# Two layers' output bias moved from TensorE into VectorE's weighing of the experts

## Chip, cores and metric

One core of a Trainium2 chip runs one launch of the kernel. The metric is the device time of a run in microseconds, as the median over runs.

## What is computed

Four layers work on x of shape (8, 128, 128). Each adds a mixture of experts on top of its own input stage. Layers 1 and 2 matter here:

```python
# layer 1: GRU over time, then 2 of 8 experts for each token
h = gelu(einsum('bsd,edf->bsef', x, W1) + b1)
all_out = einsum('bsef,efd->bsed', h, W2) + b2
out = sum(take(all_out, indices) * softmax(top2 gates))
# layer 2: a conditioned projection, then 2 of 8 experts for each token
for e in range(8):
    hdn = gelu(flat @ w1[e] + b1[e])
    out = out + (hdn @ w2[e] + b2[e]) * comb[:, e:e + 1]
```

So for each token the output bias enters as the sum over the experts e of comb[token, e] * b2[e]. Layer 0 has a router and two expert stages of its own, and layer 3 a plain recurrence (tanh) and 12 experts with three routings.

## The kernel before

Time is cut into four chunks of 32 steps; a chunk holds N = 256 tokens, as two tiles of 128. Features lie on the partitions in layers 1 and 2, tokens in the free dimension. The work of layers 0 to 2 is an order written out by hand, `UNITS`: C and F are units of layer 0, A those of layer 1, B those of layer 2. A layer has 16 units per chunk (`LU`), two per expert. In slot n every engine does the work of `UNITS[n]` and the later steps of units some slots back. TensorE makes the projections of unit n (`project`, bank U) and the down products of unit n - 2 (`down_layer`, bank Y); ScalarE makes the gelu between them. Layer 0 and the slots before unit A0 of chunk 0 (`A_START`) come first; then units A and B alternate by chunks; the last four units of a B chunk stand behind the next A chunk. Layer 3 follows when all slots are done.

The GRU of layer 1 runs one step in each slot, from layer 0's later slots up to chunk 3 of A. Its loop goes TensorE (gates, ZR and HH), ScalarE (tanh, `zr_s`), VectorE (`rh`), TensorE (HH), ScalarE (`cand_keep`), VectorE (a scan into `h_gru`), with GpSimd making `blend` and `keep` beside it. From chunk 3 of A on (`C3`) layer 3's recurrence takes its place, two steps in a slot, on TensorE and ScalarE alone.

The experts' sums: a set of one or two experts (`SETS`: 2, 2, 2, 1, 1) fills a bank Y with 256 columns each. VectorE's `weigh` multiplies the set with the routing weights of its tokens, which lie broadcast over the partitions, into `product`; `add_first` and `add_second` add its halves to `x1`. `weigh` then frees Y for TensorE. `ADDS` says how many slots after the set's last unit each step stands: for the first set (unit 3) 5, 6 and 7 slots.

The routing weights: VectorE makes them in slots 0 to 4 of a chunk (`routing`), four slots after A0 or B0 it has `mix` and turns it (`mix_turned`). SyncE stores that to DRAM (`dmix`) and loads it back, broadcast, into free room (`mix_places`); `weigh` waits for the load (`mix_loaded`).

The output bias: five slots after A0 or B0, VectorE splits `mix` into a rounded part and its rest (`split_weights`) and turns them into `combT_a` or `combT_b` (`turn_weights`). Seven slots after (`BIAS_LAG`), TensorE makes one product of 128x128 by 256 (`layer_bias`) into a bank M, and VectorE adds it to `x1` (`add_bias`). The bias rows come in 24 small loads on SyncE's queue; GpSimd splits them in eight operations between the GRU's steps 12 to 19 (`b2_part`). Banks M0 and M1 are handed out in the order of the list `X`.

At the end of these layers SyncE loads layer 3's routing weights (`l3_bc`, from `dw1`); VectorE scales layer 3's input with them (`l3_scale_first`), ScalarE rounds the result, and GpSimd or VectorE takes the rest of the rounding (`scaled_low`, `l3_low_first`), between the last weighs of layer 2.

Of the kernel before, what the change touches and what calls it, by code (L numbers as in the profile page):

```python
# [5 lines left out]
F32 = mybir.dt.float32  # L6
# [5 lines left out]
P = 128  # L12
# [58 lines left out]
BIAS_LAG = 7  # L71
# [44 lines left out]
B2_STEP = 12  # L116
# [81 lines left out]
def adaln_ffn_program(nc, a, out):  # L198
    with ExitStack() as ctx:
# [20 lines left out]
        b2 = [sb(f"l{l}_b2", [P, D], F32R) for l in (1, 2)]  # L220
# [81 lines left out]
        with ExitStack() as early:  # L302
# [7 lines left out]
            b1_in = sb("b1_in", [2 * E * Q, P], scope=early)  # L310
# [38 lines left out]
        comb_turned = sb("comb_turned", [P, TILES, 32])  # L349
# [8 lines left out]
        combT_a = sb("combT_a", [P, N], F32R)  # L358
        combT_b = sb("combT_b", [P, N], F32R)
        mix_parts = sb("mix_parts", [P, TILES, 32], F32R)  # L360
# [31 lines left out]
        def mix_loads(l, c, group):  # L392
# [33 lines left out]
        pair_ready, gru_scaled, b2_ready = sem("pair_ready"), sem("gru_scaled"), sem("b2_ready")  # L426
# [8 lines left out]
        combT_ready = sem("combT_ready")  # L435
# [32 lines left out]
            (b1_in[E * Q:, :], a["L2_ffn_b1"].rearrange("e (q p) -> (e q) p", p=P)),  # L468
# [16 lines left out]
        def b2_raw(l, part, parts=1):  # L485

            return l3_up_turned[:, l, part * D:(part + parts) * D]
# [18 lines left out]
        def _(sp):  # L506
# [12 lines left out]
            sp.wait_ge(zeros, 5)  # L519
# [99 lines left out]
        def _(pool):  # L619
# [4 lines left out]
            for t in (cond_pair[:, :], b2_raw(0, 0, 2), b2_raw(1, 0, 2), l3_b2[:, :]):  # L624
                pool.memset(t, 0.0).then_inc(zeros, 1)
            pool.memset(mix_parts[:, :, :].bitcast(F32), 0.0).then_inc(zeros, 1)
# [43 lines left out]
            pool.wait_ge(zeros, 6)  # L670
# [19 lines left out]
            def b2_part(l, part):  # L690

                if (l, part) == (0, 0):
                    pool.wait_ge(ld_bias, 16 * len(bias_loads))
                rounded = [b2_raw(l, 2 + side).bitcast(F32R) for side in range(2)]
                if part < 2:
# [1322 lines left out]
```

## Time and profile before

| | us |
|---|---|
| median of 3 runs | 579.36 |
| lowest, highest | 575.62, 579.48 |
| the profiled execution | 579.01 |
| its span, first to last instruction | 577.1 |

The profiled execution's own time is 1.91 us above its span. TensorE's granted clock is 1.0 of full speed in it. Busy time of the engines in the span: TensorE 551.0 us, VectorE 327.4, ScalarE 268.4, GpSimd 129.2. A busy share counts what an engine has running, not whether anyone waits for it; the rows below are read for who waits for whom.

### The profile page before, as it was taken

How to read it: one execution, taken by the hardware profiler on the slowest of the kernel's cores; microseconds unless marked ns; L12 is line 12 of the kernel's file. 1: busy time of each engine (PE TensorE's matmuls, PEld its weight loads, DVE VectorE, ACT ScalarE, POOL GpSimd, SP SyncE). 2: the span in 40 equal slices, each digit the busy share in tenths (PEclk: the TensorE clock that was granted, in tenths of full speed). 3: DMA queues.
4: the chain of work that ended last, by engine and by line, in shares of the span. 5: the costliest groups of instructions: out<-in, count | busy, mean ns of one | idle time of the engine just before them, and what ended most of it. 6: DMA issues, size and time to landing. Idle time of an engine off the chain costs nothing.

```text
span 577.1 us, 25574 instructions
## 1 busy us (share of the span) xinstructions
PE 551.0 (95%) x11090; PEld 411.9 (71%) x11090; DVE 327.4 (57%) x1050; ACT 268.4 (47%) x939; POOL 129.2 (22%) x460
## 2 busy tenths in 40 slices
PE   8989888799999999999999999999999999999997
PEld 8877556466777655666566666575599899898996
DVE  2784645656345355465554673588695763766414
ACT  2354653465565455555565566767523323311110
POOL 3220233222222122222322210000402401402410
PEclk9999999999999999999999999999999999999999
DMA  9491689600200202002020025243202003002000
GB/s 251 80 290 41 199 124 104 58 5 5 77 5 5 76 7 75 5 10 70 7 74 5 15 65 128 62 112 103 85 2 111 5 6 111 6 15 104 7 1 9
DMA packets 61688, 36.35 MB, mean 63 GB/s; under 512 B 30168, under 2 KB 57352, under 8 KB 61064
## 3 DMA queue, kind: packets, MB, share of 16 engines
q1 hardware_dynamic: 59168, 33.94, 23.9%
q8 instruction: 87, 1.43, 1.1%
q10 hardware_dynamic: 2408, 0.78, 0.7%
q14 instruction: 25, 0.20, 0.1%
HBM read 34.06 MB, written 0.64 MB: 60 GB/s over the span
## 4 chain that ended last, share of the span: by engine, by line
PE 73%; DVE 12%; DMA 5%; issue 4%; ACT 3%; SPq 1%; POOL 1%; DVEq 0%; POOLq 0%
PE Y L1572 30%; PE U L1572 30%; PE HH L1572 6%; PE ZR L1572 4%; PE M L1572 3%; DMA l_bc<-dmix 2%; DVE acc_a L963 2%; DMA l_bc<-dw 2%; SPq L552 1%; DMA dmix<-mix_turned 1%; DVE x L955 1%; DVE cmp_a L955 1%; DVE rh L963 1%; DVE product L955 1%; DVE cmp_b L955 1%
## 5 line engine op out<-in xcount | busy, mean ns | idle before, releaser
L1572 PE MATMUL U<-l_x,l_up 128*32 128x256 f32 x2048 | 137.8, 380 | 0.4 <-ACT gated L804 0.3
L804 ACT ACTIVATE gated<-U,b1T 128x256 f32<-128x256 f32 x256 | 106.5, 472 | 0.0
L686 POOL TENSOR_SCALAR blend<-zr_s 128x8 f32<-128x8 f32 x128 | 27.7, 217 | 217.8 <-ACT zr_s L778 217.8
L1572 PEld LDWEIGHTS U<-l_x,l_up 128*32 128x32 f32 x2048 | 60.8, 111 | 20.2 <-issue 1.0
L1047 DVE TENSOR_TENSOR_SCAN h_gru<-blend,cand_keep 128x16 f32<-128x16 f32 x128 | 25.1, 196 | 81.1 <-ACT cand_keep L782 65.9
L786 ACT ACTIVATE h<-ZR,rnn_b 128x8 f32<-128x8 f32 x128 | 34.2, 267 | 75.5 <-PE ZR L1572 75.5
L1572 PE MATMUL Y<-gated,l_dn 128*32 128x256 f32 x1024 | 68.7, 380 | 0.5 <-DVE product L955 0.5
L782 ACT ACTIVATE cand_keep<-HH 128x8 f32<-128x8 f32 x128 | 22.8, 178 | 95.1 <-PE HH L1572 95.0
L1572 PEld LDWEIGHTS HH<-rh,gru_u 128*32 128x32 f32 x1024 | 27.9, 108 | 45.1 <-DVE rh L963 38.2
L1572 PE MATMUL U<-scaled_hi,l_up_hi 128*128 128x256 f32 x192 | 57.5, 299 | 0.0
L1572 PE MATMUL U<-scaled_lo,l_up_hi 128*128 128x256 f32 x192 | 54.2, 282 | 0.0
L1572 PE MATMUL U<-scaled_hi,l_up_lo 128*128 128x256 f32 x192 | 54.1, 282 | 0.0
L1572 PEld LDWEIGHTS ZR<-h,rnn_w 128*32 128x32 f32 (+1 forms) x640 | 37.9, 125 | 17.4 <-ACT h L786 6.8
L963 DVE SCALAR_TENSOR_TENSOR acc_a<-Y,mix,acc_a 128x128 f32<-128x128 f32 x96 | 33.7, 351 | 24.3 <-PE Y L1572 21.8
L1572 PEld LDWEIGHTS HH<-h_gru,gru_u 128*32 128x32 f32 x1024 | 32.5, 108 | 20.2 <-DVE h_gru L1047 11.6
L963 DVE SCALAR_TENSOR_TENSOR rh<-zr_s,h_gru 128x8 f32<-128x8 f32 x128 | 21.0, 164 | 40.1 <-ACT zr_s L778 16.0
L1572 PE MATMUL HH<-rh,gru_u 128*32 128x8 f32 x1024 | 33.2, 181 | 9.8 <-DVE rh L963 8.8
L1572 PEld LDWEIGHTS Y<-gated,l_dn 128*32 128x32 f32 x1024 | 32.1, 111 | 11.5 <-ACT gated L804 1.3
L1572 PE MATMUL Y<-l_dn_hi,hid_hi 128*128 128x512 f32 (+1 forms) x100 | 39.8, 400 | 0.2 <-DVE acc_a L963 0.2
L1572 PE MATMUL Y<-l_dn_lo,hid_hi 128*128 128x512 f32 (+1 forms) x100 | 38.1, 383 | 0.0
L1572 PEld LDWEIGHTS U<-scaled_hi,l_up_lo 128*128 128x128 f32 x192 | 36.8, 192 | 0.1
L1572 PEld LDWEIGHTS U<-scaled_hi,l_up_hi 128*128 128x128 f32 x192 | 36.6, 190 | 0.1
(275 smaller groups left out, 1142.9 us busy)
## 6 DMA issues: line engine op xcount, KB each, us to landing
l_bc<-dw SPq DMA_DIRECT2D x4, 1536.0 KB, 6.5
stage<-L_ffn_W_dram SPq DMA_DIRECT2D x4, 768.0 KB, 8.3
w_raw<-L_ffn_W_dram SPq DMA_DIRECT2D x12, 256.0 KB, 3.2
l_bc<-dmix SPq DMA_DIRECT2D x9, 256.0 KB, 4.0
l_bc<-dmix SPq DMA_DIRECT2D x3, 768.0 KB, 6.9
l_up<-L_ffn_W_dram SPq DMA_DIRECT2D x4, 512.0 KB, 6.0
l_up<-L_ffn_w_dram SPq DMA_DIRECT2D x4, 512.0 KB, 3.6
l_dn<-L_ffn_w_dram SPq DMA_DIRECT2D x4, 512.0 KB, 4.5
```

Source lines behind the costliest of these rows:

```text
L552: sp.dma_start(dmix[done - 1, :, :, at(b * 32, 32)].rearrange("i e t -> (i e) t"), mix_turned[at(b * 32, TILES * E), :]).then_inc(mix_stor ...
L686: nc.gpsimd.tensor_scalar(z_part, zr_s[:, 0, :], 0.5, 0.5, ALU.mult, ALU.add)
L782: nc.scalar.activation(cand, HH[:, at(N + step % CT * B, B)], ACT.Tanh).then_inc(gru_cand, 1)
L786: nc.scalar.activation(h3[:, at((step + 1) * B, B)], ZR[:, at(step % CT * B, B)], ACT.Tanh, bias=rnn_b[:, 0:1]).then_inc(rnn_h, 1)
L804: last = nc.scalar.activation(gated[:, n % 4, h * N:(h + 1) * N], U[n % 2][:, h * N:(h + 1) * N], ACT.Gelu, bias=b1T[:, col:col + 1])
L955: return v.tensor_tensor(out=out, in0=in0, in1=in1, op=op)
L963: return v.scalar_tensor_tensor(out=out, in0=in0, scalar=scalar, in1=in1, op0=op0, op1=op1)
L1047: v.tensor_tensor_scan(out=h_gru[:, at(step % CT * 2 * B, 2 * B)], data0=blend[:, :], data1=cand_keep[:, :], initial=0.0, op0=ALU.mult, op ...
L1572: return nc.tensor.matmul(out, lhsT, rhs, start=start, stop=stop, skip_group_check=shared)
```

## The change

The output bias b2 of layers 1 and 2 is turned once, together with b1, into columns `b2T` with one value per feature, that is per partition. `weigh` then works one expert an operation: it takes the expert's 256 columns of Y, adds that expert's column of `b2T` and multiplies by the routing weights, in one `scalar_tensor_tensor`. A set of two experts takes two operations. `layer_bias`, `add_bias`, `split_weights`, the turning of the split weights, `b2_part`, their tiles, semaphores and loads are gone. The b2 rows come in two more small loads on ScalarE's queue. The wait for the bias loads, of which layer 3's four stay, moves to layer 3's first sums. The list `X` loses eight entries.

```diff
-BIAS_LAG = 7
...
-        ("c", 4, ("C", 5)), ("f", 4, ("F", 5)), ("logits", 5, ("C", 5)), ("sum0", BIAS_LAG, ("A", 0)),
-        ("sum1", BIAS_LAG, ("B", 0))) if unit(n - lag)[:2] == place]
+        ("c", 4, ("C", 5)), ("f", 4, ("F", 5)), ("logits", 5, ("C", 5))) if unit(n - lag)[:2] == place]
...
-            b1_in = sb("b1_in", [2 * E * Q, P], scope=early)
+            b1_in = sb("b1_in", [2 * E * Q + 2 * E, P], scope=early)
...
-            (b1_in[E * Q:, :], a["L2_ffn_b1"].rearrange("e (q p) -> (e q) p", p=P)),
+            (b1_in[at(E * Q, E * Q), :], a["L2_ffn_b1"].rearrange("e (q p) -> (e q) p", p=P)),
+            (b1_in[at(2 * E * Q, E), :], a["L1_ffn_b2"]),
+            (b1_in[at(2 * E * Q + E, E), :], a["L2_ffn_b2"]),
...
-        bias_loads = [(b2_raw(l, part // 2)[at(32 * b + part * E, E), :], a[f"L{l + 1}_ffn_b2"])
-                      for l in range(2) for b in range(P // 32) for part in range(3)]
-        bias_loads += [(l3_b2[at(32 * b, E3), :], a["L3_ffn_b2"]) for b in range(P // 32)]
+        bias_loads = [(l3_b2[at(32 * b, E3), :], a["L3_ffn_b2"]) for b in range(P // 32)]
...
-            sp.wait_ge(zeros, 5)
+            sp.wait_ge(zeros, 2)
...
             for step in range(T):
                 gru_keep_of(step)
-                if B2_STEP <= step < B2_STEP + 8:
-                    b2_part((step - B2_STEP) // 4, (step - B2_STEP) % 4)
...
                     nc.scalar.activation(b1T[:, :], m[:, 0:2 * E * Q], ACT.Copy)
+                    nc.scalar.activation(b2T[:, :], m[:, at(2 * E * Q, 2 * E)], ACT.Copy)
...
                 dve.wait_ge(y_full, j + 1)
-                by_expert = [t[:, cols].rearrange("p (e i t) -> p e i t", i=TILES, t=P) for t in (product, Y[j % 2])]
-                tt(by_expert[0], by_expert[1], mix_of(l, k, first, SET_EXPERTS[i]), ALU.mult).then_inc(y_free, 1)
+                for e in range(SET_EXPERTS[i]):
+                    by_tile = [t[:, at(e * N, N)].rearrange("p (i t) -> p i t", i=TILES) for t in (product, Y[j % 2])]
+                    last = stt(by_tile[0], by_tile[1], b2T[:, at(l * E + first + e, 1)],
+                               mix_of(l, k, first + e, 1)[:, 0, :, :], ALU.add, ALU.mult)
+                last.then_inc(y_free, 1)
                 dve.wait_ge(y_free, j + 1)
...
-            def add_bias(n):
-
-                for l, stream in enumerate("AB"):
-                    if unit(n - BIAS_LAG)[:2] == (stream, 0):
-                        k = unit(n - BIAS_LAG)[2]
-                        x = chunk_of(x1, k)
-                        tt(x, x, taken(f"sum{l}", k)[:, 0:N], ALU.add).then_inc(m_free, 1)
-                        dve.wait_ge(m_free, m_of(f"sum{l}", k) + 1)
...
-                        if back == 5:
-                            split_weights(l, k)
-                            turn_weights(mix_parts[:, :, :].bitcast(F32), comb_turned, (combT_a, combT_b)[l]).then_inc(combT_ready, 1)
...
-                tmm(m[:, 0:2 * E * Q], b1_in[:, :], ident[0:2 * E * Q, 0:2 * E * Q])
+                tmm(m[:, 0:2 * E * Q + 2 * E], b1_in[:, :], ident[0:2 * E * Q + 2 * E, 0:2 * E * Q + 2 * E])
...
-                        tmm(m[:, 0:N], b2[l][:, :].bitcast(F32), (combT_a, combT_b)[l][:, :].bitcast(F32)).then_inc(m_full, 1)
...
+                if c == 0:
+                    pe.wait_ge(ld_bias, 16 * len(bias_loads))
```

## Rows read from the trace of the kernel before

**Rows 1.** Busy time by stage: from:to us, length, busy (instructions) per engine, clock, DMA.
```profile
125.80:196.60 70.80, 69.31 (x2063) 49.10 (x2057) 33.16 (x147) 40.90 (x166) 18.23 (x96) 1.00 0.11 34
339.50:377.00 37.50, 37.47 (x968) 23.06 (x964) 21.45 (x55) 24.91 (x83) 0.00 (x0) 1.00 0.31 81
```

**Rows 2.** VectorE's timeline, a slot of layer 1: start, us, operation [idle before, releaser].
```profile
153.62 0.19 DVE L1047 TENSOR_TENSOR_SCAN h_gru<-blend,cand_keep 128x16 f32<-128x16 f32 x1 [0.79 <-ACT cand_keep L782]
...
154.58 0.17 DVE L963 SCALAR_TENSOR_TENSOR rh<-zr_s,h_gru 128x8 f32<-128x8 f32 x1 [0.18 <-ACT zr_s L778]
155.54 0.19 DVE L1047 TENSOR_TENSOR_SCAN h_gru<-blend,cand_keep 128x16 f32<-128x16 f32 x1 [0.79 <-ACT cand_keep L782]
```

**Rows 3.** VectorE's timeline, layer 2, chunk 0, bias slot and next.
```profile
187.33 0.19 DVE L1047 TENSOR_TENSOR_SCAN h_gru<-blend,cand_keep 128x16 f32<-128x16 f32 x1 [0.85 <-ACT cand_keep L782]
...
189.68 0.19 DVE L1047 TENSOR_TENSOR_SCAN h_gru<-blend,cand_keep 128x16 f32<-128x16 f32 x1 [0.79 <-ACT cand_keep L782]
191.28 0.69 DVE L955 TENSOR_TENSOR product<-Y,l_bc 128x512 f32<-128x512 f32 x1 [1.41 <-DMA l_bc<-dmix]
192.01 0.17 DVE L963 SCALAR_TENSOR_TENSOR rh<-zr_s,h_gru 128x8 f32<-128x8 f32 x1
192.76 0.19 DVE L1047 TENSOR_TENSOR_SCAN h_gru<-blend,cand_keep 128x16 f32<-128x16 f32 x1 [0.58 <-ACT cand_keep L782]
```

**Rows 4.** Groups by form: busy us, mean ns of one, idle before.
```profile
L963 DVE SCALAR_TENSOR_TENSOR acc_a<-Y,mix,acc_a 128x128 f32<-128x128 f32 x96 | 33.7, 351 | 24.3 <-PE Y L1572 21.8
...
L955 DVE TENSOR_TENSOR product<-Y,l_bc 128x512 f32<-128x512 f32 x15 | 10.3, 687 | 5.0 <-PE Y L1572 2.6 <-DMA l_bc<-dmix 2.2
...
L955 DVE TENSOR_TENSOR product<-Y,l_weighted 128x256 f32<-128x256 f32 x6 | 2.5, 421 | 0.1
```

**Rows 5.** VectorE's timeline, two accumulates of layer 0 in a row.
```profile
129.31 0.60 DVE L963 SCALAR_TENSOR_TENSOR acc_b<-Y,comb_b,acc_b 128x128 f32<-128x128 f32 x2
```

**Rows 6.** VectorE's timeline, first weighs of layer 1, chunks 0 and 2.
```profile
147.98 0.67 DVE L955 TENSOR_TENSOR product<-Y,x 128x512 f32<-128x512 f32 x1
...
290.99 0.69 DVE L955 TENSOR_TENSOR product<-Y,l_bc 128x512 f32<-128x512 f32 x1 [0.28 <-DMA l_bc<-dmix]
291.88 0.17 DVE L963 SCALAR_TENSOR_TENSOR rh<-zr_s,h_gru 128x8 f32<-128x8 f32 x1 [0.21 <-ACT zr_s L778]
```

**Rows 7.** SyncE's queue: the load behind the weigh at 147.98.
```profile
144.26 0.38 SPq L562 DMA_DIRECT2D x<-dmix  x1
```

**Rows 8.** DMA issues, the same load: size, us from issue to landing.
```profile
x<-dmix SPq DMA_DIRECT2D x1, 256.0 KB, 3.4
```

**Rows 9.** VectorE's timeline, a weigh behind the next chunk's routing.
```profile
206.47 0.69 DVE L955 TENSOR_TENSOR product<-Y,l_bc 128x512 f32<-128x512 f32 x1
207.19 0.17 DVE L963 SCALAR_TENSOR_TENSOR rh<-zr_s,h_gru 128x8 f32<-128x8 f32 x1
```

**Rows 10.** VectorE's timeline towards the end of layer 2.
```profile
378.84 0.42 DVE L955 TENSOR_TENSOR z1m_c<-M,rank_mask 128x256 f32<-128x256 f32 x1 [1.39 <-PE M L1572]
...
408.98 0.69 DVE L955 TENSOR_TENSOR l_weighted<-l_bc,l_in 128x512 f32<-128x512 f32 x1
409.59 1.50 DVE L955 TENSOR_TENSOR x<-x,product 128x256 f32<-128x256 f32 x1
```

**Rows 11.** The chain that ended last, 378 to 432 us: start, us, what.
```profile
398.88 8.67 DMA l_bc<-dw
```

**Rows 12.** TensorE's timeline behind it.
```profile
414.64 1.95 PE L1572 MATMUL Y<-gated,l_dn 128*32 128x256 f32 x32 [0.52 <-DVE product L955]
```

**Rows 13.** GpSimd's timeline at the same place.
```profile
409.08 1.72 POOL L717 TENSOR_TENSOR scaled_lo<-l_weighted,scaled_hi 128x512 fp32r<-128x512 f32 x1 [69.79 <-ACT scaled_hi L843]
```

**Rows 14.** GpSimd's timeline, the last of its bias operations.
```profile
97.36 0.46 POOL L700 TENSOR_TENSOR l_b<-l_up_turned 128x128 fp32r<-128x128 f32 x1
```

**Rows 15.** VectorE's timeline, the scan beside it.
```profile
97.51 0.36 DVE L1047 TENSOR_TENSOR_SCAN h_gru<-blend,cand_keep 128x16 f32<-128x16 f32 x1 [0.75 <-POOL cand_keep L688]
```

**Rows 16.** ScalarE's timeline, the first sigmoid.
```profile
15.91 0.26 ACT L754 ACTIVATE sig_a<-score 128x64 f32<-128x64 f32 x1 [1.64 <-DVE score L955]
```

More of the change, by code:

```diff
@@ L219, in adaln_ffn_program @@
         rnn_b = sb("rnn_b", [D, 1])
-        b2 = [sb(f"l{l}_b2", [P, D], F32R) for l in (1, 2)]
+        b2T = sb("b2T", [P, 2 * E])
         gate_w = sb("gate_w", [P, 2, E])
@@ L425, in adaln_ffn_program @@
         l1_split, z_scaled, pre_full, l2_gelu = sem("l1_split"), sem("z_scaled"), sem("pre_full"), sem("l2_gelu")
-        pair_ready, gru_scaled, b2_ready = sem("pair_ready"), sem("gru_scaled"), sem("b2_ready")
+        pair_ready, gru_scaled = sem("pair_ready"), sem("gru_scaled")
         w1_turned, w1_hi, w1_split, w2_hi = sem("w1_turned"), sem("w1_hi"), sem("w1_split"), sem("w2_hi")
@@ L623, in _ @@
                                base=0, pattern=[[-1, P]], channel_multiplier=1).then_inc(ident_made, 1)
-            for t in (cond_pair[:, :], b2_raw(0, 0, 2), b2_raw(1, 0, 2), l3_b2[:, :]):
+            for t in (cond_pair[:, :], l3_b2[:, :]):
                 pool.memset(t, 0.0).then_inc(zeros, 1)
-            pool.memset(mix_parts[:, :, :].bitcast(F32), 0.0).then_inc(zeros, 1)
             own(pool.memset(rank_mask[:, :], 1.0 / (D * R)))
@@ L669, in _ @@
             pool.wait_ge(m_free, m_of("mid", 1) + 1)
-            pool.wait_ge(zeros, 6)
+            pool.wait_ge(zeros, 3)
             own(nc.gpsimd.tensor_tensor(out=pair_bias[:, 3 * D:], in0=pair_bias[:, 3 * D:], in1=cond_pair[:, :], op=ALU.add))
@@ L688, in gru_keep_of @@
                 nc.gpsimd.tensor_tensor(out=keep, in0=zh[:, :], in1=h, op=ALU.mult).then_inc(gru_keep, 1)
[L690 to L695, printed above, removed]
-                    own(nc.gpsimd.tensor_copy(rounded[part], b2_raw(l, part)))
-                if part == 2:
-                    own(nc.gpsimd.tensor_tensor(out=b2_raw(l, 1), in0=b2_raw(l, 1), in1=rounded[1].bitcast(F32), op=ALU.subtract))
-                if part == 3:
-                    nc.gpsimd.tensor_tensor(out=b2[l][:, :], in0=rounded[0].bitcast(F32), in1=b2_raw(l, 1), op=ALU.add).then_inc(b2_ready, 1)
             for step in range(T):
                 gru_keep_of(step)
-                if B2_STEP <= step < B2_STEP + 8:
-                    b2_part((step - B2_STEP) // 4, (step - B2_STEP) % 4)
             pool.wait_ge(y_full, DOWNS.index(AT["F", 5, CHUNKS - 1]) + 1)
@@ L1330, in layer_sums @@
                     v.tensor_copy(l2_x[:, :], l2_in[:, :]).then_inc(m_free, 1)
-            def split_weights(l, k):
-                dve.wait_ge(comb_ready, routed(l, k))
-                exact = grp(mix, TILES, E)
-                parts = mix_parts[:, :, :].rearrange("p i (s e) -> p i s e", e=E)
-                if (l, k) == (0, 0):
-                    dve.wait_ge(zeros, 5)
-                own(v.tensor_copy(parts[:, :, 0:3:2, :], exact.unsqueeze(2).to_broadcast([P, TILES, 2, E])))
-                own(tt(parts[:, :, 1, :], exact, parts[:, :, 0, :], ALU.subtract))
             def turn_weights(weights, turned, on_groups):
@@ L1359, in routing @@
                 for l, stream in enumerate("AB"):
-                    for back in (0, 1, 2, 3, 4, 5):
+                    for back in (0, 1, 2, 3, 4):
                         if unit(n - back)[:2] != (stream, 0):
@@ L1846, in sums_l0 @@
                     last.then_inc(m_full, 1)
-            def layer_bias(n):
-                for l, stream in enumerate("AB"):
-                    if unit(n - BIAS_LAG)[:2] == (stream, 0):
-                        k = unit(n - BIAS_LAG)[2]
-                        m = bank(f"sum{l}", k)
-                        pe.wait_ge(combT_ready, 2 * k + l + 1)
-                        if k == 0:
-                            pe.wait_ge(b2_ready, l + 1)
-                        if (l, k) == (0, 0):
-                            pe.wait_ge(ld_bias, 16 * len(bias_loads))
-                        tmm(m[:, 0:N], b2[l][:, :].bitcast(F32), (combT_a, combT_b)[l][:, :].bitcast(F32)).then_inc(m_full, 1)
             def l2_pre(n):
@@ L1930, in _ @@
                 sums_l0(n)
-                layer_bias(n)
                 l2_pre(n)
```

11 lines of the change are left out of this document (removed).

## The prediction

> **What bounds the kernel now.** I first read the stages. In the layer stage TensorE is busy 69.31 of 70.80 us, and 37.47 of 37.50 us where the second recurrence has taken over from the first [rows 1]. A busy share says that TensorE is full. It does not say that every product on it is paid for, because in this stage a slot is also closed by a loop through three engines: VectorE's scan makes the state, TensorE makes the gates, ScalarE the tanh, VectorE the reset product `rh`, TensorE and ScalarE the candidate, and VectorE scans again. So the second view is VectorE's timeline, with the scans as the slots' ticks. A slot in which nothing is late lasts 155.54 - 153.62 = 1.92 us. In it `rh` waits for ScalarE, and the scan comes 0.96 us after it, because the candidate's product stands behind a projection on TensorE [rows 2]. A slot that holds a bias product lasts 189.68 - 187.33 = 2.35 us, so the product costs 0.43 us there [rows 3]. Where VectorE is late, `rh` starts right behind its work and the scan follows 0.75 us after it (192.01 to 192.76 [rows 3]); the slot is then as long as VectorE makes it. From the plain slot, `rh` can be up to 1.92 - 0.75 = 1.17 us behind the scan before that costs time, and a weigh takes 0.67 of it [rows 6]; 0.50 us are left for its start, the gaps and a longer weigh.
>
> The third view is what ended VectorE's idle time. In the slot right behind the bias product, the first weigh of layer 2 waited 1.41 us for a transfer, the routing weights that come back from DRAM [rows 3]. This is the place that decides, since the product that goes away stands in front of that wait.
>
> **What goes.** Eight bias products, one per chunk and layer, at 0.43 us: 3.44 us if all of it were path. Also VectorE's splits and their turning (four short operations, in slots without a weigh) and eight sums of 256 columns. Those sums stand in the slots that the product had lengthened, so they were hidden, and they give nothing of their own.
>
> **What comes.** Each of the 24 weighs of two experts becomes two operations of 256 columns with a per-partition scalar; the 16 single ones take the scalar form. No row shows this shape. The nearest is the accumulate from PSUM with such a scalar, 351 ns for 128 columns; the plain products are 421 ns for 256 and 687 ns for 512, so a column costs (687 - 421)/256 = 1.04 ns, and 256 columns with the scalar cost 351 + 128 x 1.04 = 484 ns [rows 4]. Two accumulates in a row last 0.60 us together, where their group's mean is about 0.35 us each, so the second starts about 0.09 us before the first ends [rows 5]. A pair is 2 x 484 - 90 = 878 ns, 0.19 us above 0.69. The lower bound is no price for the scalar, 2 x 421 - 90 = 0.75 us, 0.06 above; the upper one is no overlap and a gap, 2 x 484 + 40 = 1.01 us, 0.32 above. I take 0.19, from the row of the same form. A single one is 0.06 longer (0 to 0.10).
>
> The Trainium skill, page "VectorE: DVE Perf Modes", section "The DRAIN you can't avoid", says that the next operation waits until the pipe has emptied, and its "Rules for kernel authors" ask for few operations; this speaks against the split. By that rule the pair would cost the upper bound; [rows 5] show two operations overlapping, so here I side with the row.
>
> **Layer 2, chunks 0 to 2.** In chunk 0 the weigh starts at 191.28, when the transfer has landed, and `rh` follows at once, at 192.01 [rows 3]. The transfer starts from routing work four slots earlier, before anything that the change removes, so it lands at the same time. Taking 0.43 us of TensorE away in front of it only lengthens the wait; the weigh then ends 0.19 later, and so does the slot. Chunks 1 and 2 have the same pattern, with shorter waits. I count all three as +0.19: +0.57.
>
> **Layer 1, chunks 0 to 2.** In chunk 0 the weigh starts at 147.98 [rows 6]. Its transfer was issued at 144.26 and takes 3.4 us: 147.66 [rows 7, 8]. With the product gone VectorE could start at 147.98 - 0.43 = 147.55, so the transfer now decides, at about 147.70. The pair ends at 148.58 and `rh` starts at 148.61, 1.17 us behind a scan at 147.44: just within what the slot allows, so the whole 0.43 is gained: -0.43. In chunk 2 the weigh already starts on the landing at 290.99, and `rh` waited for ScalarE until 291.88 [rows 6]; the pair ends at 291.87, so the slot ends where it did: 0. Chunk 1 I put between them, at -0.25. Together -0.68.
>
> **Slots that VectorE closes.** When layer 2's third weigh meets the next chunk's routing, `rh` starts as soon as the weigh is done (206.47 + 0.69, then 207.19 [rows 9]). There are two such slots with the recurrence, chunks 0 and 1: +0.38. Four single weighs of layer 2 meet the next routing in the same way: +0.24. The other weighs of the stage lie in the room of their slots.
>
> **The last chunk.** Layer 1's product of chunk 3 lies where TensorE is full and VectorE has 1.39 us of idle time in front of the next thing that it takes from TensorE [rows 10]; it gives its 0.43. From there VectorE is busy without a pause up to the routing weights, with two single weighs on the way, +0.12, so layer 3's weights are ordered 0.31 earlier. Layer 2's last product gives nothing: behind it the chain passes through that transfer, 8.67 us, and on through VectorE to a weigh for which TensorE waited until 414.64 [rows 11, 12]. Two pairs are on that stretch: +0.38. There is a second price. The sum at 409.59 took 1.50 us, while GpSimd ran from 409.08 to 410.80 [rows 10, 13]; an operation of its width takes 0.42 [rows 4]. So a VectorE operation that starts behind GpSimd's waits for it. The first longer pair moves the next scaling from 408.98 to 409.17, past GpSimd's start [rows 10, 13], so that the scaling waits in place of the sum, and GpSimd's second operation comes later as well. Between nothing and one more such wait of 1.0, I take +0.25. Stage end: -0.31 + 0.38 + 0.25 = +0.32.
>
> The Trainium skill, page "SBUF — State Buffer", section "Who interferes with whom", says that a VectorE operation with two SBUF inputs and a GpSimd operation that reads SBUF block each other, the one that starts first going first. It would let the new weighs pass GpSimd, as one of their inputs is PSUM, and make the scalings wait; the held sum [rows 10, 13] agrees with it.
>
> **The small parts.** GpSimd's eight operations that split the bias rows go. One of them lay under a scan, which took 0.36 us and not 0.19 as elsewhere [rows 2, 14, 15]; four scans at most are hit, so -0.6 to 0, and I take -0.3. The bias rows now come by two more issues on ScalarE's queue ahead of the first sigmoid. At some 0.4 us an issue [rows 7] that is 0.8 us; what hides it is ScalarE's wait of 1.64 us there [rows 16], and without that cover it would cost 0.8 us. SyncE loses 24 issues of some 0.4 us; behind them stand the weights of layer 1, which then load earlier and are not waited for. Its first wait on the zeroed tiles, and GpSimd's queue, get shorter. The 16 more columns of one transpose and ScalarE's one small copy more are hundredths. No wait is added but one on four small loads, long landed, in layer 3; the matmul there and its bank stand behind it. For the freed bank turns I find no later owner that waits.
>
> **The sum**, against the profiled execution's 579.01 us (0.35 below the median of the runs, 579.36): 0.57 - 0.68 + 0.62 + 0.32 - 0.30 = +0.53, so 579.5 us. The gain is there on TensorE and is spent on waiting for the weights.
>
> **Rivals.**
> One: TensorE's time is paid in full. For it speaks that TensorE is full nearly everywhere [rows 1]; it decides if the routing weights land about half a microsecond earlier than in this profile. Against it stands a wait on the landing in the very next slot [rows 3, 6]. It would give 579.0 - 3.44 - 0.30 = 575.3 us.
> Two, slower: the pair costs its upper bound and the lock on GpSimd takes a whole operation more. The first means +0.13 at the seven places where a pair is on the path, +0.9; the second +0.75 at the end of the stage. This gives 579.5 + 1.65 = 581.2 us. It decides as soon as the scaling starts after GpSimd does, by 0.1 us; for it speaks the 1.50 us sum [rows 10]; against it, that the sum which now follows the held scaling may then pass freely.
> Three: the change of timing in the first 50 us (loads that start earlier) moves stalls of the earlier stage one way or the other. The runs of the kernel before lie 3.9 us apart without any change, so I count 2 us each way, around 577.5 or 581.5.
>
> **How the numbers follow.** Forecast (the transfer takes the product's place) 0.54, rival one 0.16, two 0.10, three 0.06, and 0.14 for something that I have not seen, over 5.8 us either way. A measurement here tells about 1% from no change, 5.8 us. None of the cases that I have worked out reaches that; the unseen 0.14 I split into 0.08 faster and 0.06 slower. The range goes from rival one, 575.2, to rival two with 0.6 more, for GpSimd's term at zero and a part of the issues unhidden, 581.8.
>
> **What would show it.** Right: no products of turned weights on TensorE; weigh operations of 0.45 to 0.5 us in pairs of 0.85 to 0.9; the waits of the first weigh for the routing weights grow from 1.4 to about 1.8 us in chunk 0 of layer 2, and appear in chunks where there were none; the slot with the product falls from 2.35 to 1.92 and the next one grows; layer 3's weights ordered about 0.3 us earlier, TensorE resuming later behind them. Wrong: the first weighs do not wait and the stage from 126 to 340 us is 2 us shorter; or a single 256-column operation takes over 0.55 us; or the last stretch grows by more than 1 us.

## The result and the profile after

The kernel after takes 573.62 us in the median, the kernel before 579.48 in the same rounds; the ratio is 0.9946, with a 95% interval from 0.9924 to 0.9967. The ratio and its interval leave out the slow runs of both kernels; the medians are of all 19 runs each, and their quotient is 0.990. The forecast was 579.5 us, in a range from 575.2 to 581.8. The time lies below that range. The profiled execution after took 571.74 us with a span of 570.0, against 579.01 and 577.1 before: 7.1 us of span between two executions, more than the ratio says, since the one after is the shortest of its kernel.

I cut both spans where VectorE's scans of the GRU give a tick that both kernels have: the first scan, the 32nd (the GRU's chunk 0 is done; the layer stage begins) and the 128th (the GRU ends). The three stretches of after, by stage (from:to us, length, busy time and instructions of TensorE, weight loads, VectorE, ScalarE and GpSimd, clock, DMA share, GB/s):

```profile
52.00:116.89 64.89, 58.80 (x2015) 39.85 (x2010) 39.74 (x172) 36.34 (x140) 18.06 (x96) 1.00 0.52 112
116.89:332.47 215.58, 206.96 (x5856) 133.87 (x5849) 107.12 (x430) 121.26 (x503) 56.69 (x290) 1.00 0.11 33
332.47:570.00 237.53, 230.91 (x2856) 188.59 (x2848) 143.71 (x324) 89.41 (x262) 39.60 (x31) 1.00 0.17 53
```

The same three of before:

```profile
52.00:125.80 73.80, 61.56 (x2041) 41.38 (x2043) 40.72 (x174) 36.26 (x140) 20.60 (x104) 1.00 0.66 103
125.80:339.30 213.50, 209.01 (x5904) 137.76 (x5898) 111.22 (x444) 121.34 (x503) 56.85 (x290) 1.00 0.11 34
339.30:577.10 237.80, 232.22 (x2872) 190.24 (x2864) 143.88 (x326) 89.39 (x262) 39.89 (x30) 1.00 0.17 53
```

The first stretch got 8.9 us shorter, the layer stage 2.1 us longer, the rest 0.3 shorter. So the time came from a stretch in which the change takes nothing off TensorE, and the stage in which it takes eight products away became longer.

In that first stretch of before, TensorE stands three times with nothing to wait for that the trace names. From its timeline (start, length, operation, idle time ahead of it and what ended that):

```profile
81.71 0.40 PE L1572 MATMUL U<-h,l_up 128*32 128x256 f32 x1 [1.86 <-issue]
...
90.90 0.41 PE L1572 MATMUL U<-h,l_up 128*32 128x256 f32 x2 [1.25 <-issue]
...
111.31 0.42 PE L1572 MATMUL U<-l_in,l0f_up 128*32 128x256 f32 x4 [2.92 <-issue]
```

With the smaller ones that is 6.8 us of waits on "issue" in the whole first stretch; after has none there. In the same 38 us SyncE's four loads of layer 3's first weights run, in pieces of 128 bytes. The queues from 74 to 112 us, before (packets, MB, share of 16 engines' time; q1 carries the loads, the queue called "instruction" the engines' own programs):

```profile
DMA packets 25688, 3.79 MB, mean 100 GB/s; under 512 B 24656, under 2 KB 25680, under 8 KB 25680
...
q1 hardware_dynamic: 25680, 3.67, 92.0%
q8 instruction: 7, 0.11, 1.6%
```

And after:

```profile
DMA packets 25108, 3.55 MB, mean 93 GB/s; under 512 B 24656, under 2 KB 25096, under 8 KB 25096
...
q1 hardware_dynamic: 25096, 3.37, 55.2%
q8 instruction: 10, 0.16, 1.9%
```

The same pieces take 92.0% of the engines' time in one kernel and 55.2% in the other (by these shares and counts 22 and 13 ns a packet on average), and in the kernel where they are slow only 7 blocks of instructions come in (16 KB each, 0.11 MB by 7) where 10 come in the other. The waits on "issue" fit these blocks: three of the blocks in before begin to arrive at 78.6, 87.8 and 108.2 us, and TensorE goes on at 81.71, 90.90 and 111.31, each time 3.1 us later. The Trainium skill, page "Runtime: NRT & Kernel Launch", section "Instruction fetch mechanics", says that an engine fetches its program in blocks of 16 KB by a transfer queue of its own and that the step from one block to the next is mostly hidden; the size agrees with these rows, the second part does not hold here, with 6.8 us of stalls.

The layer stage did what the prediction described. Where [rows 3] show the slot with the product and the next one, after has:

```profile
178.24 0.19 DVE L1021 TENSOR_TENSOR_SCAN h_gru<-blend,cand_keep 128x16 f32<-128x16 f32 x1 [0.85 <-ACT cand_keep L756]
...
180.15 0.19 DVE L1021 TENSOR_TENSOR_SCAN h_gru<-blend,cand_keep 128x16 f32<-128x16 f32 x1 [0.85 <-ACT cand_keep L756]
182.09 0.88 DVE L937 SCALAR_TENSOR_TENSOR product<-Y,b2T,l_bc 128x256 f32<-128x256 f32 x2 [1.75 <-DMA l_bc<-dmix]
183.01 0.17 DVE L937 SCALAR_TENSOR_TENSOR rh<-zr_s,h_gru 128x8 f32<-128x8 f32 x1
183.75 0.19 DVE L1021 TENSOR_TENSOR_SCAN h_gru<-blend,cand_keep 128x16 f32<-128x16 f32 x1 [0.58 <-ACT cand_keep L756]
```

The slot falls from 2.35 to 1.91 us, the next grows from 3.08 to 3.60, the wait for the routing weights from 1.41 to 1.75. Over the whole layer stage VectorE's weighs wait for those weights 5.5 us in five places, where it was 2.2 us in three (total, times, longest; after, then before):

```profile
DVE product L937 <- DMA l_bc<-dmix: 5.5, 5, 1.7
```
```profile
DVE product L955 <- DMA l_bc<-dmix: 2.2, 3, 1.4
```

### The profile page after: what moved, and what is told of

It is laid out like the page before. It is cut to its first block, busy times and chain, and to the rows that moved or that the text cites. A ratio compares the mean times of both kernels' runs of the same rounds, so it can differ in the third digit from the quotient of the medians.

```text
span 570.0 us, 25387 instructions
## 1 busy us (share of the span) xinstructions
PE 543.9 (95%) x11026; PEld 403.6 (71%) x11026; DVE 322.5 (57%) x1034; ACT 268.5 (47%) x940; POOL 125.6 (22%) x449
## 3 DMA queue, kind: packets, MB, share of 16 engines
q8 instruction: 86, 1.41, 1.1%
## 4 chain that ended last, share of the span: by engine, by line
PE 69%; DVE 12%; issue 6%; DMA 5%; ACT 4%; POOL 2%; SPq 1%; ACTq 1%; DVEq 0%; POOLq 0%
PE Y L1524 28%; PE U L1524 28%; PE HH L1524 6%; PE ZR L1524 4%; DMA l_bc<-dmix 3%; PE M L1524 3%; DVE acc_a L937 2%; DMA dmix<-mix_turned 2%; DVE product L937 1%; DVE rh L937 1%; DVE cmp_a L929 1%; SPq L540 1%; ACTq L720 1%; DVE h_gru L1021 1%; ACT cand_keep L756 1%
## 5 line engine op out<-in xcount | busy, mean ns | idle before, releaser
L1524 PE MATMUL U<-l_x,l_up 128*32 128x256 f32 x2048 | 136.1, 380 | 0.1
L1524 PEld LDWEIGHTS U<-l_x,l_up 128*32 128x32 f32 x2048 | 59.5, 111 | 20.0 <-ACT gated L778 1.0
L760 ACT ACTIVATE h<-ZR,rnn_b 128x8 f32<-128x8 f32 x128 | 34.2, 267 | 75.3 <-PE ZR L1524 75.3
L1524 PE MATMUL HH<-rh,gru_u 128*32 128x8 f32 x1024 | 31.8, 180 | 14.3 <-DVE rh L937 13.2
```

Of the source, the lines that this page charges most:

```text
L760: nc.scalar.activation(h3[:, at((step + 1) * B, B)], ZR[:, at(step % CT * B, B)], ACT.Tanh, bias=rnn_b[:, 0:1]).then_inc(rnn_h, 1)
L1524: return nc.tensor.matmul(out, lhsT, rhs, start=start, stop=stop, skip_group_check=shared)
```

## The experiments

Two things had to be found: what made the first stretch shorter, and why the layer stage became longer. The table has all kernels; "off" is how many bytes the tile that the four loads fill begins behind a multiple of 128 (from the compiled program's table of tiles), "early" the time from the first to the 32nd scan, "layers" from the 32nd to the 128th, both of the profiled execution.

| kernel | off | median us | ratio to before (95%) | early | layers |
|---|---|---|---|---|---|
| before | 64 | 579.48 | | 69.46 | 213.50 |
| before, again | 64 | 578.99 | 0.999 (0.995 to 1.003) | 73.08 | 212.36 |
| before, bias loads late | 64 | 580.65 | 1.005 (1.002 to 1.008) | 74.73 | 212.06 |
| before, 64 bytes in | 0 | 571.25 | 0.992 (0.989 to 0.995) | 62.88 | 213.81 |
| before, first weights alone | 0 | 572.31 | 0.991 (0.988 to 0.995) | 62.40 | 212.63 |
| before, first weights by 32 | 96 | 578.37 | 0.998 (0.995 to 1.002) | | |
| after | 0 | 573.62 | 0.995 (0.992 to 0.997) | 62.22 | 215.58 |
| after, again | 0 | 574.72 | 0.991 (0.987 to 0.994) | 64.09 | 215.07 |
| after, bias loads back | 0 | 572.22 | 0.991 (0.988 to 0.995) | 62.50 | 214.85 |
| after, loads and split back | 0 | 572.37 | 0.989 (0.985 to 0.993) | 63.16 | 215.81 |
| after, 64 bytes in | 64 | 580.60 | 1.007 (1.002 to 1.012) | 68.06 | 214.26 |
| after, first weights twice | 0 | 576.40 | 0.996 (0.993 to 1.000) | 65.48 | 215.52 |
| after, one weigh a pair, no bias | 0 | 570.55 | 0.991 (0.987 to 0.994) | 63.90 | 214.43 |
| before, 64 bytes in, no product | 0 | 571.99 | 0.988 (0.983 to 0.992) | 63.48 | 213.29 |
| before, 64 bytes in, one store | 0 | 570.20 | 0.984 (0.980 to 0.988) | 64.81 | 212.97 |
| after, one store | 0 | 568.03 | 0.980 (0.976 to 0.984) | 63.13 | 211.24 |

(The kernel moved by 32 bytes has no stretches here, as the profile is of the longest of its twelve executions.)

**Is it the kernel or the execution?** The kernel before, unchanged:

> The kernel before, unchanged: is the stretch from 76 to 111 us, where TensorE stood three times for its own instructions (1.86, 1.25 and 2.92 us, ended by nothing that the trace names) while the four loads of layer 3's first weights took 5.7 to 6.9 us each, a property of the kernel or of one execution? Theory K (the kernel's order of loads makes it): the stalls come again at about the same steps, 12, 16 and 25, 5 to 6 us in sum, and the ratio to the kernel before is 1.000. Theory C (chance of the execution): the four loads take 5.1 to 6.0 us each as in the trace of after, the three stalls are gone, and the profiled execution takes about 573 us, 6 less. The late rise of TensorE's speed (256-column products of 260 ns until 9.9 us, against 5.8 us in after) is told apart in the same way.

The kernel: TensorE's waits on "issue" came to 8.4 us, q1's share to 93.2%, and the early part was even longer. Its waits of 3.52 and 2.91 us, too, end 3.0 us after a block begins to arrive (87.3 and 108.7, then 90.26 and 111.72). What was chance is the first 54 us: the first scan came at 54.11 us here and at 56.34 in the first profile of before, and it lies between 53.56 and 56.34 over all these kernels, so 1.67 us of the 8.9 are that. (Where it is late, TensorE is slow for longer at the start: four products of 256 columns take 1.91 us at 8.15 in before, and 1.03 us at 6.79 in after.)

The profile of this repeat shows a second price of the stalls. TensorE stood from 86.74 to 90.26; the stretches around it, in the columns of the stages above:

```profile
84.00:88.00 4.00, 2.74 (x99) 1.80 (x87) 2.99 (x11) 0.72 (x5) 1.76 (x8) 1.00 1.43 104
88.00:92.00 4.00, 1.74 (x50) 1.37 (x51) 0.77 (x3) 0.62 (x2) 0.00 (x0) 0.89 0.02 4
92.00:96.00 4.00, 4.00 (x111) 2.73 (x107) 1.30 (x7) 1.45 (x8) 1.56 (x8) 0.69 0.11 18
```

TensorE's granted clock falls from 1.00 to 0.89 and 0.69, that is, for a part of these 8 us it is at the lower of its two levels, 1.2 in place of 2.4 GHz; behind the stall that ends at 111.72 it falls to 0.63 in the same way. The first profile of before has the stalls and no such fall. Of the 86 executions of before that count in the ratios of these experiments (with the repeat), 64 show a mean granted clock of 0.997 or less and take 578.8 us on average; the other 22, at 0.999 or 1.000, take 575.3. Of the 24 of the two kernels below that move before's loaded tile to a multiple of 128, 22 are at 0.999 or 1.000. So a part of what the place of the tile costs is paid through the clock: some 2.6 us of before's mean (3.5 us in 64 of 86), if longer stalls in the same executions have no share in it, which the times don't tell.

**Loads or GpSimd?** Three kernels put back, or moved, what the change takes from SyncE and GpSimd:

```
# before, bias loads late
-            for dst, src in bias_loads:
+            for dst, src in bias_loads[24:]:
                 sp.dma_start(dst, src).then_inc(ld_bias, 16)
...
+            for dst, src in bias_loads[:24]:     # behind layer 2's weights
+                sp.dma_start(dst, src).then_inc(ld_bias, 16)
# after, bias loads back; the next kernel has GpSimd's two clearings and b2_part, too
+        bias_loads = [(b2_raw(l, part // 2)[at(32 * b + part * E, E), :], a[f"L{l + 1}_ffn_b2"])
+                      for l in range(2) for b in range(P // 32) for part in range(3)]
```

> Before, with the 24 small loads of the bias rows moved on SyncE's queue from ahead of layer 1's weights to behind layer 2's weights; everything else, the products and GpSimd's eight operations too, as before. Theory Q (the 24 issues ahead of the weights are the cause, by the times at which the large loads run): the weights of layer 1 are ordered about 7 us earlier, as in after, and the time falls by most of what after gained in the early stage, 5 to 8 us, below after's time because the layer stage keeps its products: 570 to 574 us. Theory G (GpSimd's split, which still stands here): no change, 579. Theory C: no change within 0.5% against the kernel before in the same rounds, whatever the single profile shows.

> After, with the 24 small loads put back at their old place on SyncE's queue, into a tile that is free by then; nobody computes with them. Theory Q: layer 1's weights are ordered about 7 us later again and the early stage is as in before: 578 to 581 us, ratio 1.000 or 1 to 2 us above before, because the layer stage is 2.1 us longer in after. Theory G: stays at after's time, 573 to 574, ratio 0.994. Theory C: ratio 0.994 to 1.000 with the profile taking one form or the other.

> After, with the 24 small loads, GpSimd's two clearings of their tile and its eight split operations of steps 12 to 19 all put back; only the products, VectorE's splits and sums are gone and the weighs are after's. So the early stage is that of before and the layer stage that of after. If the gain is all early and the layer stage lost 2.1 us, as a comparison of the two traces step by step says: 580 to 582 us, ratio 1.002 to 1.006. If the gain is from TensorE's eight products (rival one of the prediction): 575 to 576, ratio 0.994. Against the run with the loads alone the difference is GpSimd's: theory G says 4 us or more, theory Q at most 0.6.

All three theories that I had then fell. With the loads late, before got no faster (580.65); with all of it put back, after stayed where it was (572.22 and 572.37), and its loads stayed quick (q1 at 54.5 and 56.4%). What the kernels of one family share, and the other's lack, is where their tiles lie. The tiles stand one behind the other in the order of the code. The change takes two rows of 512 bytes a partition out ahead of the large tiles and puts one of 64 in: 960 bytes, seven and a half times 128. The loaded tile begins at byte 43840 in before, 64 behind a multiple of 128, so each 128-byte piece lies across such a multiple; in after it begins at 42880, which is one. In the kernel with everything put back it begins at 43904: one as well.

**The place of the tiles.** Three kernels, with nothing changed but unused bytes:

```
# 64 bytes in: the same line in before (behind the bias rows) and in after (behind b2T)
+        sb("pad", [P, 16])
# first weights alone, in before
+        sb("pad", [P, 16])
         with ExitStack() as raw:
             stage = sb("stage", [P, E3 * F], scope=raw)
...
         l3_up = (l3_up_hi, sb("l3_up_lo", [P, E3, F], F32R))
+        sb("pad_after", [P, 16])
```

> Before, with an unused tile of 64 bytes a partition set in ahead of the large tiles, and nothing else. In before, the tile that the four loads of layer 3's weights fill begins at byte 43840 of a partition, 64 bytes behind a multiple of 128, as do all the large tiles; in after it begins at 42880, a multiple of 128. Those loads write pieces of 128 bytes. Theory A (the place: a 128-byte piece that lies across a multiple of 128 costs more): with the pad the tile begins at 43904, a multiple of 128; the four loads take 5.1 to 6.0 us as in after, TensorE's three waits for its own instructions vanish, and since the layer stage keeps before's products and single weighs, this kernel beats after by the 2 to 3 us that after lost there: 569.5 to 571.5 us, ratio about 0.985. Theory W (after's shorter instruction streams make the gain, wherever the tiles lie): no change, 578 to 579, ratio 1.000.

> After, with an unused tile of 64 bytes a partition ahead of the large tiles, which puts them 64 bytes behind a multiple of 128, as in before. Theory A: the slow loads and TensorE's waits come back, and the layer stage is 2 to 3 us longer than before's: 580 to 582 us, ratio 1.003 to 1.006; this is then the price of the change itself, at an equal place of the tiles. Theory W: as after, 573.5, ratio 0.994.

> Before, with 64 unused bytes ahead of the two tiles through which layer 3's first weights go (the loaded one and the turned one, and what later takes their place) and 64 more behind them, so that these alone move to a multiple of 128 and all other tiles stay 64 bytes off. If the four loads are the whole of it: as the kernel with one pad, 569.5 to 571.5, ratio 0.985. If other loads (weights of the layers, routing weights) or the engines gain too from the place: between that and 578.6, by what those give.

64 unused bytes make before 0.8% faster (1.5% was expected of the place) and after slower than before. Moving only the loaded tile (and those that share its room) does as much as moving all. The queues between 74 and 112 us and TensorE's waits on "issue" (total, times, longest) in before with 64 bytes in:

```profile
q1 hardware_dynamic: 25213, 3.43, 56.1%
```
```profile
PE Y L1573 <- issue: 0.6, 1, 0.6
```

in before with the first weights alone moved:

```profile
q1 hardware_dynamic: 24720, 3.18, 53.6%
```
```profile
PE ZR L1574 <- issue: 0.4, 1, 0.4
```

and in after with 64 bytes in:

```profile
q1 hardware_dynamic: 25361, 3.51, 91.7%
```
```profile
PE U L1525 <- issue: 3.8, 3, 1.9
PE Y L1525 <- issue: 1.1, 2, 0.8
PE ZR L1525 <- issue: 0.8, 1, 0.8
```

So the gain is that of the place. At an equal place 64 bytes off, the change costs time: after with 64 bytes in is 0.7% (0.2 to 1.2) above before. The size is less certain than that interval: the medians of all their runs differ by 0.5%, and both kernels scatter over some 10 us.

**How far the rule goes.** Two more kernels:

```
# before, first weights by 32: the two pads are [P, 8] and [P, 24]
# after, first weights twice
+                for t in (stage[:, :], l3_up_turned[:, :, :].rearrange("p e f -> p (e f)")):
+                    sp.dma_start(t[at(b * 32, 32), :].rearrange("p (j d) -> p j d", d=32),
                                  a["L3_ffn_W1"]...[:, :, at(b * 32, 32)]).then_inc(ld_w1, 16)
```

> As the kernel before with layer 3's first weights alone moved (which took 572.3 us, ratio 0.991), but by 32 bytes and not by 64: the loaded tile begins at byte 43872, 96 behind a multiple of 128, so that each 128-byte piece still lies across such a multiple, with 32 bytes on one side. Theory A1 (a piece across a multiple of 128 costs, wherever it is cut): the four loads take 6 to 7 us each and TensorE waits for its instructions, 578 to 580 us, ratio 1.000. Theory A2 (only the place 64 bytes off is bad): 572, ratio 0.991. If a cut off the 64-byte marks is worse still: above 580.

> After, with each of the four loads of layer 3's first weights ordered a second time right behind the first, into a tile that is free by then, at a multiple of 128 bytes too; nobody reads the copies. The transfer engines are then busy with 128-byte pieces for about 10 us in each of the four turns instead of 5 to 6. Theory O (TensorE stops because its own instructions wait behind the load, however well that is placed): stalls of 1 to 3 us come back, 577 us or more. Theory S (only pieces across a multiple of 128 hold up the fetch of instructions): as after, 573.5 to 574.7, with no stall over 1 us.

The first gave no gain: 96 bytes off is as bad as 64, as far as the interval tells. What exactly costs at these places is not separated, since at 64 and at 96 bytes off every piece lies across a multiple of 128, every second one also across a multiple of 256, and none begins at a multiple of 128. The second lies between its two theories. Its queues and TensorE's waits:

```profile
q1 hardware_dynamic: 50118, 6.79, 111.4%
q8 instruction: 9, 0.15, 1.6%
```
```profile
PE ZR L1525 <- issue: 1.1, 1, 1.1
PE U L1525 <- issue: 1.1, 2, 0.8
PE HH L1525 <- issue: 0.4, 1, 0.4
```

With twice the pieces, well placed, TensorE loses 2.6 us to "issue", against 6.8 with half as many across the multiples. The other well-placed kernels lose 0 to 2.1 us, and the ratio of 0.996 is not clear of after's 0.991 and 0.995. So slow pieces do delay the blocks of instructions; that quick ones do so when there are more of them is suggested and not shown, and by which way the two are tied (a queue, a port) no run here shows.

**Why the layer stage is longer.** Five kernels with the product take 212.1 to 213.8 us for it, mean 212.9; six with after's weighs take 214.3 to 215.8, mean 215.2. First, VectorE's part of the change undone:

```
-                for e in range(SET_EXPERTS[i]):
-                    ...
+                by_expert = [t[:, cols].rearrange("p (e i t) -> p e i t", i=TILES, t=P) for t in (product, Y[j % 2])]
+                last = tt(by_expert[0], by_expert[1], mix_of(l, k, first, SET_EXPERTS[i]), ALU.mult)
```

> After, with each pair weighed again by one product of 512 columns as in before, and single ones by one of 256; the bias rows of layers 1 and 2 are left out of the result. This takes away all that the change adds on VectorE and keeps all that it takes away. If the longer weighs are what after lost in the layer stage: 2 us less than after, 571.5 us. By the prediction's sum (0.57 + 0.62 + 0.38 of it for pairs and singles): 1.6 us less, 572. If the loss is the wait for the routing weights itself, which no weigh makes longer or shorter: as after, 573.5.

It took 570.55 us, and the stage 214.43. That is 0.8 us under the mean of the six, though within their span, so by this one trace the longer weighs are at most some 0.8 us of the 2.3. Its weighs still wait, 5.6 us in sum. Then the product alone taken away, from before with 64 bytes in (`layer_bias`, `add_bias` and their bank turns are not called):

> The kernel before with the pad of 64 bytes, without the eight bias products and the eight sums that take them; the bias rows of layers 1 and 2 are left out of the result. VectorE's splits and their turning stay, and so do the weighs. If the product is paid for where it stands (0.43 us eight times): 568 us, a stretch of 210 us. If the landing of the routing weights takes its place, as the prediction has it: 0 to 1 us less than with the product, a stretch of 212 to 213.5 us. The kernel after with one weigh a pair, which leaves out the splits as well, took 214.4 us for that stretch; if this one does too, then taking the product away makes the waits longer than it was itself.

571.99 us, and the stage 213.29, above the mean of the kernels that have the product and within their span. Its weighs wait 4.0 us for the routing weights, where those five kernels have 0.6 to 3.7. Taking eight products off a TensorE that is 98% busy gave nothing in this stage; the times (ratio 0.988, and 0.992 with the product, in other rounds) do not settle it. The slot next to the former product of layer 2, chunk 0, in this kernel:

```profile
182.19 0.69 DVE L955 TENSOR_TENSOR product<-Y,l_bc 128x512 f32<-128x512 f32 x1 [0.92 <-DMA l_bc<-dmix]
182.91 0.17 DVE L963 SCALAR_TENSOR_TENSOR rh<-zr_s,h_gru 128x8 f32<-128x8 f32 x1
183.66 0.19 DVE L1047 TENSOR_TENSOR_SCAN h_gru<-blend,cand_keep 128x16 f32<-128x16 f32 x1 [0.58 <-ACT cand_keep L782]
```

Weigh, `rh` and scan stand right behind the landing. If that is what holds the stage, an earlier landing must free it. SyncE stores the routing weights by four transfers of 2 KB, one behind the other; these kernels use one, of all 128 rows:

```
-                for b in range(P // 32):
-                    sp.dma_start(dmix[done - 1, :, :, at(b * 32, 32)].rearrange("i e t -> (i e) t"),
-                                 mix_turned[at(b * 32, TILES * E), :]).then_inc(mix_stored, 16)
+                sp.dma_start(dmix_rows[done - 1, :, :].rearrange("r (b t) -> b r t", b=P // 32),
+                             mix_turned[:, :]).then_inc(mix_stored, 16)
```

> After, with the routing weights of a chunk and layer stored to DRAM by one transfer instead of four (all 128 rows of the turned tile, the unused ones too), so that SyncE issues three times less, about 0.4 us each, between the turning and the load that brings them back. Theory D (in the layer stage after is held by the landing of the routing weights, which it waits for in all six chunks and layers, 0.4 to 2.1 us each): the waits shrink by up to 1.2 us each, and the stretch from the 32nd to the 128th scan of the recurrence, 214.3 to 215.8 us in four kernels with after's weighs, falls to about 212; time 570.5 us, 3 less than after. Theory V (after is held by VectorE's longer weighs): the waits shrink but the stretch falls by less than 1 us.

> The kernel before with the pad of 64 bytes, with the same single store. There the first weigh of a layer waits in two or three of six places only, because TensorE's bias product fills the time. By theory D it gains less than after does: 0.5 to 1.5 us, 570 to 571 us, a stretch of about 212 us; if it gains as much as after does, 2 to 3 us, then the wait is no matter of the product that went.

> After, unchanged, in the same rounds: 573.5 us, ratio about 0.993, and the stretch from the 32nd to the 128th scan between 214.3 and 215.8 us. The kernel before with the pad had ratio 0.992 and 571.25 us; if after's is not above that, the change itself has no price that the times can show, whatever the traces say.

SyncE's queue for layer 2, chunk 0, in after and then in after with one store: from the store to the load that waits for it, 3.74 and 1.99 us.

```profile
173.64 2.32 SPq L540 DMA_DIRECT2D dmix<-mix_turned  x4
177.38 0.90 SPq L550 DMA_DIRECT2D l_bc<-dmix  x2
```
```profile
174.97 0.52 SPq L540 DMA_DIRECT2D dmix<-mix_turned  x1
176.96 0.87 SPq L550 DMA_DIRECT2D l_bc<-dmix  x2
```

In the second kernel no weigh of the stage waits for a transfer any more. The same slot as above:

```profile
181.49 0.19 DVE L1021 TENSOR_TENSOR_SCAN h_gru<-blend,cand_keep 128x16 f32<-128x16 f32 x1 [0.85 <-ACT cand_keep L756]
181.92 0.88 DVE L937 SCALAR_TENSOR_TENSOR product<-Y,b2T,l_bc 128x256 f32<-128x256 f32 x2 [0.25 <-issue]
...
183.58 0.19 DVE L1021 TENSOR_TENSOR_SCAN h_gru<-blend,cand_keep 128x16 f32<-128x16 f32 x1 [0.58 <-ACT cand_keep L756]
```

The slot is 2.09 us in place of 3.60, the stage 211.24, and the time 568.03 us: 6.7 less than after in the same rounds, and the best of all. Of that the layer stage of the two traces has 3.8 us; where the rest lies was not followed. Before gains nothing from it in the layer stage, which stays at 212.97, within the span of the kernels with four stores; by its times it is open what it gains (570.20 and 571.25 us, but ratios of 0.984 and 0.992, from different rounds). In these rounds after with one store is 2.2 us below before with one store (the intervals of the two ratios overlap; the layer stage of the traces is 1.7 shorter): with the weights in time, the change seems to gain.

What the change costs with four stores is known less well. The pair of kernels 64 bytes off says 0.7%; of those at a multiple of 128, after, again, has ratio 0.991 and before with 64 bytes in 0.992, which no one can tell apart. The traces, as means of six kernels with after's weighs and five with the product, give +2.3 us for the layer stage and -0.8 for what follows it (237.7 against 238.5 us), so +1.5.

Not settled is why the wait grows by more than the product was. In chunk 2 of layer 2 the first weigh begins 10.2 to 10.5 us behind the 120th scan in all five kernels with the product, 10.5 to 11.3 in the six with after's weighs, though the store is ordered 3.06 us behind that scan in both. In all of them the weights land just ahead of it: 10.0 to 10.4 us behind the scan with the product, 10.5 to 11.2 without; what delays the landing in after the runs do not tell.

## Why the prediction was wrong

**What bounds the kernel now** was right for the layer stage: the wait that the product covers decides, as the kernels without the product and with one store show. It left out the stretch from 52 to 126 us, where TensorE's busy share was 83% and its longest waits ended on "issue".

**The small parts** is the step that failed. It priced what goes from SyncE and GpSimd, and there it was near: no run shows a gain from the loads, and GpSimd's split makes 0.7 us between the two traces with loads back. It gave no price to the rows that go from memory, 1024 bytes out and 64 in, and so to the place of every tile behind them. That was 7.2 us of early part in the two traces, and 0.8% or some 5 us in the ratio of before with 64 bytes in, a part of it through the lower clock behind the stalls. The 0.8 us of ScalarE's two issues did come out of their cover: VectorE's operation behind the first sigmoid waited 1.16 us (0.32 before), which the scatter of the first scan's time hides.

**Rival three** had the right place, stalls of the earlier stage, but by loads that start earlier, which moved nothing, and at 2 us either way, a third of what there was.

**Layer 2, chunks 0 to 2** (+0.57) was mis-sized. Slots that should shrink by the product and grow by as much and 0.19 more: as means of five kernels each, the slots with the product lost 0.43 in chunk 0 but 0.10 in chunks 1 and 2, where ScalarE's work for layer 3's weights closes the slot anyway at 2.25; the slots behind grew by 0.90, 0.50 and 0.97. Net +0.47, +0.40 and +0.87, so +1.74. The wait came in every chunk, as stated, but longer.

**Layer 1, chunks 0 to 2** (-0.68) came to -0.46 by the same means: -0.20, -0.27 and 0.01. **Slots that VectorE closes** (+0.62) came to +0.66: +0.37 in the two slots of pairs and +0.29 in the four of single weighs. [rows 9] have their counterpart in after; the weigh and `rh` behind it:

```profile
197.46 0.88 DVE L937 SCALAR_TENSOR_TENSOR product<-Y,b2T,l_bc 128x256 f32<-128x256 f32 x2
198.37 0.17 DVE L937 SCALAR_TENSOR_TENSOR rh<-zr_s,h_gru 128x8 f32<-128x8 f32 x1
```

**What comes** was right in size: a pair takes 0.88 us, as worked out (878 ns), and one operation 478 ns (484):

```profile
L937 DVE SCALAR_TENSOR_TENSOR product<-Y,b2T,l_bc 128x256 f32<-128x256 f32 x36 | 16.0, 478 | 15.1 <-DMA l_bc<-dmix 11.6 <-PE Y L1524 3.4
```

Twice 478 is 0.96, so the two overlap by 0.08, as [rows 5] had it, and the upper bound of 1.01 did not come. The Trainium skill, page "VectorE: DVE Perf Modes", section "The DRAIN you can't avoid", adds to the rule that the prediction cites that a next operation which is not held starts earlier; the overlap agrees with that.

**The last chunk** (+0.32): layer 3's routing weights, VectorE and TensorE behind them, in after:

```profile
399.28 0.69 DVE L929 TENSOR_TENSOR l_weighted<-l_bc,l_in 128x512 f32<-128x512 f32 x1 [3.54 <-DMA l_bc<-dw]
399.89 0.87 DVE L937 SCALAR_TENSOR_TENSOR product<-Y,b2T,h_gru 128x256 f32<-128x256 f32 x2
400.79 1.75 DVE L929 TENSOR_TENSOR l_weighted<-l_bc,l_in 128x512 f32<-128x512 f32 x1
...
403.52 1.52 DVE L929 TENSOR_TENSOR x<-x,product 128x256 f32<-128x256 f32 x1
405.07 1.65 DVE L929 TENSOR_TENSOR l_weighted<-l_bc,l_in 128x512 f32<-128x512 f32 x1
```
```profile
407.65 1.93 PE L1524 MATMUL Y<-gated,l_dn 128*32 128x256 f32 x32 [1.73 <-DVE product L937]
```

The scaling at 400.79, ordered 0.1 us behind GpSimd's start at 400.71, took 1.75 us in place of 0.69: the held operation of [rows 10, 13] moved to it, as forecast. That agrees with the rule that the prediction cites from the Trainium skill, page "SBUF — State Buffer", section "Who interferes with whom". TensorE waits 1.73 there, where [rows 12] have 0.52. Even so it resumes 407.65 - 332.47 = 75.2 us behind the last scan, against 75.3 before: the stretch got no longer, since the work ahead of it became shorter by as much. Layer 3's weights were ordered 58.0 us behind the last scan (390.45) in place of 59.6 (398.88), 1.6 us earlier where 0.31 was forecast. **Rival one**, the products paid in full, is refuted by the layer stage, and comes true in part only with one store (1.7 us there). **Rival two**: the lock was there, the pair's upper bound not.

In sum: the layer stage and the rest were forecast at +0.8 and came to +1.8 in the two traces; the early stretch, forecast at -0.3, to -8.9, of which 7.2 are the place of the tiles and 1.7 the scatter of the start.

## What to carry to other kernels

A change that adds or removes a tile moves all tiles behind it: work out where the targets of transfers in small pieces begin, before and after, and if they come to lie on a multiple of the piece or off one, the difference belongs in the sum ahead of everything else. Waits of an engine on "issue" beside a busy transfer queue were time of the kernel here and not noise. A product in front of a wait on a transfer can be free, as here; whoever takes it away should make the transfer earlier first.

## What the runs showed of the hardware

Loads in pieces of 128 bytes took 92% of the engines' time where each piece lay across a multiple of 128 bytes of a partition, and 54 to 56% where none did (74 to 112 us of the kernels shown above). Where they took 92%, TensorE waits for blocks of its own program, up to 3.5 us at a time, and in most executions of before its granted clock is lower for a while (0.69 in 4 us behind such a wait). A single transfer of 16 KB brought the routing weights back earlier than four of 2 KB: from store to load 1.99 us in place of 3.74.
